# Feed-forward: the second adapter product and the bias, one fp32 matmul as two fp32r matmuls of split values

## The chip, the cores and the metric

The kernel runs on one core of a Trainium2 chip. The metric is the device time of one execution in microseconds. Engines are named as in the profile: PE is TensorE, DVE is VectorE, ACT is ScalarE, POOL is GpSimd, SP is SyncE; a name with a q, such as ACTq, is an instruction of that engine's sequencer, DMA issues above all.

## The reference, cut to what matters

The program has an attention part and a feed-forward part. Only the second is touched. It takes 4096 tokens of 512 features (128 batch entries of 32 tokens), multiplies them with W, adds a bias and a low-rank adapter that is chosen per batch entry, and then multiplies the result with a 4-bit quantised matrix:

```python
base_out = jnp.einsum('bti,oi->bto', x, W) + b
A = lora_As[adapter_mapping]            # 16 columns for each batch entry
Bm = lora_Bs[adapter_mapping]           # 16 rows for each batch entry
lora_h = jnp.einsum('bti,bir->btr', x, A)
lora_out = jnp.einsum('btr,bro->bto', lora_h, Bm)
y = base_out + lora_out * SCALING
...
out = jnp.einsum('bsi,io->bso', y, w) + bias
x = x + out
```

## The kernel before, in words

`ffn_weights` (line 1034 on) folds the quantised matrix into W, into every adapter's second factor and into the bias, so that afterwards one layer is left: x times C, plus h times the chosen rows of B, plus one bias row. C is kept as a high and a low fp32r part (`fc_hi`, `fc_lo`). The folded second factors of all 32 adapters are computed in four blocks, copied by VectorE to `b_out` (line 1158) and stored by SP to the scratch tensor `lora_bf` in device memory (line 1105). The bias row goes into row 64 of each of the four `b_rows` tiles (line 1154).

`feed_forward` (line 1230 on) runs over 32 tiles of 128 tokens, in 16 pairs; a loop turn holds two pairs, that is four tiles, one for each of four buffers (`RING`). Its parts, by engine:

- PE, `turn` (1312): four transposes of a tile's rows `x1`, in fp32, to `xt_ps`. They are put into the middle of the layer of the tile two before.
- ACT, `step` (1366, 1368): copies the transposed tile to `xt` and converts it to `xt_hi`. DVE, `split` (1419): the low part `xt_lo`.
- PE, `adapt` (1324): the first adapter products of the two tiles of a pair, to `h_ps`. DVE, `keep_own` (1430): a mask that keeps each batch entry's own 16 rows, to `h_t`, whose row 64 is ones.
- PE, `layer`: twelve fp32r matmuls of 128x512 (1337 to 1339), and then one fp32 matmul of `h_t` with `b_rows` (1342), which adds the adapter and the bias. It is this matmul that the change replaces. The profile shows it as two rows for each.
- DVE, `finish` (1438): adds x1 and gives `y`.
- ACT's queue, `exchange`: once y is done, issues the load of the x1 rows of the tile four later (1380), the store of y (1375), and one of the four gathers of `b_rows` for the tile four later (`gather`, 1384 and 1385: the slot number is read into a register, and then the rows are loaded).
- SP's queue: the other three gathers of each tile (1268, 1269).
- POOL, `select` (1291): copies the chosen first factors.

Each engine works through its instructions in the order in which the code writes them. Order and waits are written by hand. ACT's order in one pair is: the two steps of the pair, and then the exchanges of the two tiles of the pair before it.

Of the kernel before, what the change touches and what calls it, by code (L numbers as in the profile page):

```python
# [15 lines left out]
F32 = mybir.dt.float32  # L16
F32R = mybir.dt.float32r
F16 = mybir.dt.float16
I32 = mybir.dt.int32
ALU = mybir.AluOpType  # L20
# [3 lines left out]
P = 128  # L24
B, S, D = 128, 32, 512
NTOK = B * S
# [12 lines left out]
R = 16  # L39
# [994 lines left out]
def ffn_weights(nc, t, f, scratch):  # L1034
# [3 lines left out]
    with ExitStack() as ctx:  # L1038
# [16 lines left out]
        lora_bp = sb("lora_bp", [P, 4, D])  # L1055
        bt_hi = sb("bt_hi", [P, 4, 4, P], F32R)
        bt_lo = sb("bt_lo", [P, 4, 4, P], F32R)
        b_out = sb("b_out", [P, 4, D])
        z_ps = [ps(f"z_ps{i}", [P, D]) for i in range(2)]
        sc_ps = [ps(f"sc_ps{i}", [P, D]) for i in range(2)]  # L1060
        turn_ps = [ps(f"bt_ps{i}", [P, 4, P]) for i in range(2)]
# [17 lines left out]
        mul_copied = sem("mul_copied")  # L1079
        c_hi_done = sem("fc_hi_done")  # L1080
        bias_done = sem("bias_done")
        b_stored = f["b_stored"]
        block = ctx.enter_context(nc.Block())
        packed, b_raw, bias = f["packed"], f["b_raw"], f["bias"]
# [2 lines left out]
        @block.sync  # L1087
        def _(sp):
            wv = t["L0_cond2_W"].rearrange("(kk jh j) i -> jh kk j i", jh=2, j=4)
            for jh in range(2):  # L1090
                sp.dma_start(w_raw[jh * HP:(jh + 1) * HP, :, :], wv[jh]).then_inc(w_in, 16)
            sp.dma_start(lora_b[:, :, :], t["L0_cond2_lora_Bs"].rearrange("(m s) r o -> (s r) m o", m=4))\
                .then_inc(lora_in, 16)

            sp.dma_start(f["slots"][:, :], t["itok_B_0_23"].rearrange("(a b) -> a b", a=1)).then_inc(f["const_in"], 16)
            for half in range(2):
                sp.dma_start(f["mask"][64 * half:64 * half + 64, :], t["adapter_mask"]).then_inc(f["const_in"], 16)
            sp.dma_start(f["adapters"][:, :, :], t["L0_cond2_lora_As"].rearrange("s (p k) r -> p s (k r)", k=KB))\
                .then_inc(f["const_in"], 16)
            sp.wait_ge(f["x_stored"], 16 * NC)  # L1100
            for q in range(RING):
                sp.dma_start(f["x1"][q][:, :], x1_rows[q * P:(q + 1) * P, :]).then_inc(f["x1_in"][q], 16)
            for m in range(4):
                sp.wait_ge(mul_copied, 5 + m + 1)
                sp.dma_start(scratch["lora_bf"][m * P:(m + 1) * P, :], b_out[:, m, :]).then_inc(b_stored, 16)

        @block.vector
        def _(dve):
# [42 lines left out]
            dve.wait_ge(mul_copied, 5)  # L1151
            dve.wait_ge(f["rows_zero"], 6)
            for q in range(4):
                ins = nc.vector.tensor_copy(f["b_rows"][q][64:65, :], b_row[64:65, :])
            ins.then_inc(bias_done, 1)
            for m in range(4):
                dve.wait_ge(mul_done, 6 + m)
                nc.vector.tensor_copy(b_out[:, m, :], b_ps[m][:, :]).then_inc(mul_copied, 1)

        @block.scalar  # L1160
        def _(act):
            act.wait_ge(f["raw_in"], 16 * F_LOADS)
            act.wait_ge(w_in, 32)
            nc.scalar.activation(w_hi[:, :, :], w_raw[:, :, :], ACT.Copy).then_inc(w_hi_done, 1)
            act.wait_ge(lora_in, 16)
            for m in range(4):
                nc.scalar.activation(lora_bp[:, m, :].rearrange("s (j jh kk) -> s j jh kk", j=4, jh=2),
                                     lora_b[:, m, :].rearrange("s (kk jh j) -> s j jh kk", jh=2, j=4), ACT.Copy)\
                    .then_inc(b_ordered, 1)
            for m in range(4):  # L1170
                act.wait_ge(bt_turned, m + 1)
                nc.scalar.activation(bt_hi[:, m, :, :], turn_ps[m % 2][:, :, :], ACT.Copy).then_inc(bt_hi_done, 1)
            for k in range(4):
                act.wait_ge(mul_done, k + 1)
                nc.scalar.activation(f["c_hi"][:, k, :], mul_ps[k % 2][:, :], ACT.Copy).then_inc(c_hi_done, 1)

        @block.gpsimd
        def _(pool):

            for q in range(4):  # L1180
                nc.gpsimd.memset(f["b_rows"][q][64:128, :], 0.0).then_inc(f["rows_zero"], 1)
            for q in range(2):
                nc.gpsimd.memset(f["h_t"][q][64:128, :], 0.0).then_inc(f["rows_zero"], 1)
            pool.wait_ge(f["rows_zero"], 6)
            for q in range(2):
                nc.gpsimd.memset(f["h_t"][q][64:65, :], 1.0).then_inc(f["rows_zero"], 1)
            pool.wait_ge(f["rows_zero"], 8)
            pool.wait_ge(w_hi_done, 1)
            nc.gpsimd.tensor_tensor(w_lo[:, :, :], w_raw[:, :, :], w_hi[:, :, :].bitcast(F32), ALU.subtract)\
                .then_inc(w_lo_done, 1)  # L1190
# [39 lines left out]
def feed_forward(nc, t, f, scratch, out):  # L1230

    TURN_AT = 2
    with ExitStack() as ctx:
# [16 lines left out]
        a_ordered = sem("a_ordered")  # L1250
        h_done = sem("h_done")
        h_masked = sem("h_masked")
        f_done = sem("f_done")
        y_done = sem("y_done")
        y_out = [sem(f"y_out{i}") for i in range(RING)]
# [5 lines left out]
        @block.sync  # L1261
        def _(sp):
            sp.wait_ge(const_in, 64)

            def gather(n, q, batches):

                for b in range(batches):
                    s = sp.value_load(slots[0:1, bass.ds(n * BT + b, 1)], min_val=0, max_val=NSLOT - 1)
                    sp.dma_start(f["b_rows"][q][b * R:(b + 1) * R, :], scratch["lora_bf"][bass.ds(s * R, R), :])\
                        .then_inc(b_rows_in[q], 16)  # L1270

            sp.wait_ge(f["b_stored"], 64)
            for q in range(RING):
                gather(q, q, BT)
            with sp.Fori(1, NT // RING) as i:
                for q in range(RING):
                    sp.wait_ge(f_done, RING * i + q - RING + 1)
                    gather(RING * i + q, q, BT - 1)
# [23 lines left out]
        def _(pe):  # L1302
# [25 lines left out]
            def layer(i, q, first, turn_next):  # L1328
                n, p = RING * i + q, q % 2
                pe.wait_ge(xt_lo_done, n + 1)  # L1330
                pe.wait_ge(xt_hi_done, n + 1)
                if not (first and q < 2):
                    pe.wait_ge(y_done, n - 1)
                for k in range(KB):
                    if k == TURN_AT and turn_next:
                        turn(*turn_next)
                    pe.matmul(f_ps[p][:, :], xt_hi[q][:, k, :], f["c_hi"][:, k, :], start=(k == 0), stop=False)  # L1337
                    pe.matmul(f_ps[p][:, :], xt_hi[q][:, k, :], f["c_lo"][:, k, :], start=False, stop=False)  # L1338
                    pe.matmul(f_ps[p][:, :], xt_lo[q][:, k, :], f["c_hi"][:, k, :], start=False, stop=False)  # L1339
                pe.wait_ge(h_masked, n + 1)  # L1340
                pe.wait_ge(b_rows_in[q], 64 * (i + 1))
                pe.matmul(f_ps[p][:, :], f["h_t"][p][:, :], f["b_rows"][q][:, :], start=False, stop=True).then_inc(f_done, 1)  # L1342

            def body(i, first, last=False):

# [14 lines left out]
        def _(act):  # L1360
            def step(i, q, first):
# [5 lines left out]
                act.wait_ge(xt_copied, n + 1)  # L1367
                nc.scalar.activation(xt_hi[q][:, :, :], xt[q][:, :, :], ACT.Copy).then_inc(xt_hi_done, 1)

            def exchange(n, q, load_next=True):  # L1370

                act.wait_ge(y_done, n + 1)
# [9 lines left out]
            def gather(n, q):  # L1382
                b = BT - 1
                s = act.value_load(slots[0:1, bass.ds(n * BT + b, 1)], min_val=0, max_val=NSLOT - 1)
                act.dma_start(f["b_rows"][q][b * R:(b + 1) * R, :], scratch["lora_bf"][bass.ds(s * R, R), :])\
                    .then_inc(b_rows_in[q], 16)

            act.wait_ge(const_in, 64)
# [2 lines left out]
            def body(i, first, last=False):  # L1391

                for m in range(2):
                    step(i, 2 * m, first)
                    step(i, 2 * m + 1, first)
                    if m == 0 and not first:
                        for q in (2, 3):
                            exchange(RING * (i - 1) + q, q)
# [14 lines left out]
        def _(dve):  # L1413
# [8 lines left out]
            def keep_own(i, m, first):  # L1422
# [2 lines left out]
                dve.wait_ge(h_done, pair + 1)  # L1425
                for p in range(2):
                    if not (first and m == 0):
                        dve.wait_ge(f_done, 2 * pair + p - 1)
                    rows = slice(64 * p, 64 * p + 64)
                    nc.vector.tensor_tensor(f["h_t"][p][0:64, :], h_ps[m][rows, :], mask[rows, :], ALU.mult)\  # L1430
                        .then_inc(h_masked, 1)

            def finish(i, q, first):
                n, p = RING * i + q, q % 2
# [24 lines left out]
def build(nc, t, out):  # L1459
    dram = lambda name, shape: nc.dram_tensor(name, shape, F32).ap()  # L1460
    scratch = {
        "q_t0": dram("s_q_t0", [P, NTOK]), "q_t1": dram("s_q_t1", [QR1, NTOK]), "k_t": dram("s_k_t", [P, NTOK]),
        "kc": dram("s_kc", [NTOK, KVR]), "x1": dram("s_x1", [NTOK, D]), "lora_bf": dram("s_lora_bf", [NSLOT * R, D]),
    }
    with ExitStack() as outer:

# [9 lines left out]
        with ExitStack() as ctx:  # L1476
# [8 lines left out]
        sb = lambda name, shape, dt=F32: outer.enter_context(nc.sbuf_tensor(name, shape, dt))  # L1485
        f.update({
            "c_hi": sb("fc_hi", [P, KB, D], F32R), "c_lo": sb("fc_lo", [P, KB, D], F32R),
            "b_rows": [sb(f"b_rows{i}", [P, D]) for i in range(RING)],
            "h_t": [sb(f"h_t{i}", [P, P]) for i in range(2)],
            "slots": sb("slots", [1, B], I32), "mask": sb("mask", [P, P]),  # L1490
            "adapters": sb("adapters", [P, NSLOT, KB * R]),
            "x1": [sb(f"x1_{i}", [P, D]) for i in range(RING)],
# [33 lines left out]
```

## Time and profile before

| what | us |
|---|---|
| median of 3 runs (1185.56 to 1190.02) | 1188.68 |
| the profiled execution, its own time | 1187.71 |
| its span, first to last instruction | 1185.5 |
| PE busy | 1119.1 |
| feed-forward loop, first pair's adapter product to the end of the span | 1029.61 to 1185.5 |

The profile is of one execution, and times in it are counted from the start of its span. A row of the order of time tells start, duration, engine, line, operation and tiles; what stands in brackets is idle time of the engine before it and what ended it. Matmuls overlap, so what a matmul costs is read from the distance of starts. The granted clock is 1.00 where TensorE runs at 2.4 GHz and 0.50 where it runs at 1.2 GHz.

### The profile page before, as it was taken

The numbers are of one execution on the slowest core, as the hardware profiler recorded it, in microseconds if no ns is written. First come the engines' busy times: TensorE is split into PE (matmuls) and PEld (weight loads), VectorE is DVE, ScalarE is ACT, GpSimd is POOL, SyncE is SP. The second block draws the span as 40 slices with busy tenths as digits, with TensorE's granted clock in tenths as the row PEclk, the third lists the DMA queues.
The fourth block names the chain that finished last, engine by engine and source line by source line (L and its number), as shares of the span: only waits on it lengthen the run. The fifth ranks groups of instructions, "written<-read, shape, count | busy, mean of one in ns | idle before, by whom it ended". The sixth has DMA issues, their size and how long they took to land. (4 is left out here: it accounts for less than half of the span.)

```text
span 1185.5 us, 24709 instructions
## 1 busy us (share of the span) xinstructions
PE 1119.1 (94%) x8128; PEld 911.6 (77%) x8128; DVE 676.6 (57%) x1029; ACT 436.0 (37%) x866; POOL 263.9 (22%) x400
## 2 busy tenths in 40 slices
PE   5999975899999999999999999999999985799998
PEld 5888854788778887888888887888788863577776
DVE  2455532766667666676676766766667547333332
ACT  4777752333323333333323332333333313122221
POOL 2112101232222322232222322232223202122210
PEclk9999976899999999999999999999999996899999
DMA  7676712213232232322322323223232226144453
GB/s 204 205 214 222 216 41 82 63 48 99 63 94 80 53 99 56 91 80 66 98 65 70 92 66 95 80 52 98 58 91 80 56 64 162 47 140 135 134 144 111
DMA packets 89544, 118.86 MB, mean 100 GB/s; under 512 B 26651, under 2 KB 42530, under 8 KB 89382
## 3 DMA queue, kind: packets, MB, share of 16 engines
q1 hardware_dynamic: 79974, 101.79, 30.4%
q10 hardware_dynamic: 9536, 16.65, 4.6%
q8 instruction: 17, 0.28, 0.1%
q14 instruction: 17, 0.14, 0.0%
HBM read 60.71 MB, written 24.12 MB: 72 GB/s over the span
## 5 line engine op out<-in xcount | busy, mean ns | idle before, releaser
L914 POOL TENSOR_TENSOR rot<-rot_a,rot_b 128x512 f32<-128x512 f32 x128 | 192.9, 1517 | 612.3 <-DVE rot_b L942 612.3
L805 PE MATMUL o_ps<-n_hi,c_hi 128*128 128x512 f32 x512 | 209.5, 409 | 2.5 <-DVE c_lo L980 2.5
L807 PE MATMUL o_ps<-n_hi,c_lo 128*128 128x512 f32 x512 | 203.1, 397 | 0.0
L806 PE MATMUL o_ps<-n_lo,c_hi 128*128 128x512 f32 x512 | 202.8, 396 | 0.0
L980 DVE TENSOR_TENSOR c_lo<-bank,c_hi 128x1024 fp32r<-128x1024 f32 x64 | 78.4, 1225 | 155.3 <-ACT c_hi L878 155.3
L753 PE MATMUL bank<-q_split,w_hi 128*128 128x256 f32 x512 | 146.0, 285 | 9.2 <-DVE q_split L930 9.2
L754 PE MATMUL bank<-q_split,w_lo 128*128 128x256 f32 x512 | 145.6, 284 | 0.0
L755 PE MATMUL bank<-q_split,w_hi 128*128 128x256 f32 x512 | 145.5, 284 | 0.0
L757 PE MATMUL bank<-q_split,w 128*128 128x256 f32 x512 | 145.5, 284 | 0.0
L756 PE MATMUL bank<-q_split,w 128*128 128x256 f32 x512 | 145.4, 284 | 0.0
L805 PEld LDWEIGHTS o_ps<-n_hi,c_hi 128*128 128x128 f32 x512 | 96.8, 189 | 46.3 <-issue 27.6
L882 ACT ACTIVATE soft<-soft 128x1024 f32<-128x1024 f32 x32 | 34.0, 1061 | 248.2 <-DVE soft L956 248.2
L863 ACT ACTIVATE heads<-bank 64x512 f32<-64x512 f32 x128 | 75.9, 593 | 134.0 <-PE bank L757 134.0
L878 ACT ACTIVATE c_hi<-bank 128x1024 fp32r<-128x1024 f32 x64 | 65.7, 1027 | 139.6 <-PE bank L790 77.2
L807 PEld LDWEIGHTS o_ps<-n_hi,c_lo 128*128 128x128 f32 x512 | 96.8, 189 | 23.0
L806 PEld LDWEIGHTS o_ps<-n_lo,c_hi 128*128 128x128 f32 x512 | 96.9, 189 | 19.1
L753 PEld LDWEIGHTS bank<-q_split,w_hi 128*128 128x128 f32 x512 | 98.9, 193 | 13.1 <-ACT q_split L854 10.9
L754 PEld LDWEIGHTS bank<-q_split,w_lo 128*128 128x128 f32 x512 | 99.1, 194 | 1.4
L755 PEld LDWEIGHTS bank<-q_split,w_hi 128*128 128x128 f32 x512 | 99.0, 193 | 0.0
L756 PEld LDWEIGHTS bank<-q_split,w 128*128 128x128 f32 x512 | 98.9, 193 | 0.0
L757 PEld LDWEIGHTS bank<-q_split,w 128*128 128x128 f32 x512 | 98.8, 193 | 0.0
L942 DVE TENSOR_TENSOR rot_a<-bank,tab 128x512 f32<-128x512 f32 x128 | 85.9, 671 | 21.5 <-PE bank L757 21.3
(146 smaller groups left out, 1886.6 us busy)
## 6 DMA issues: line engine op xcount, KB each, us to landing
heads<-rot SPq DMA_DIRECT2D x512, 64.0 KB, 2.0
x_in<-in_x SPq DMA_DIRECT2D x16, 512.0 KB, 6.0
wo<-in_L_attn_w_o SPq DMA_DIRECT2D x8, 1024.0 KB, 5.6
x_res<-in_x SPq DMA_DIRECT2D x16, 512.0 KB, 4.1
s_x<-x_out SPq DMA_DIRECT2D x16, 512.0 KB, 3.1
out<-y ACTq DMA_DIRECT2D x32, 256.0 KB, 3.2
x<-s_x ACTq DMA_DIRECT2D x28, 256.0 KB, 3.0
b_rows<-s_lora_bf SPq DMA_DIRECT2D x100, 32.0 KB, 2.0
```

The source lines that it names most:

```text
L753: pe.matmul(out, w["w0_hi"][:, cols], q_split[:, 0, :], start=True, stop=False)
L754: pe.matmul(out, w["w0_lo"][:, cols], q_split[:, 0, :], start=False, stop=False)
L755: pe.matmul(out, w["w0_hi"][:, cols], q_split[:, 1, :], start=False, stop=False)
L756: pe.matmul(out, w["w1"][:, cols], q_split[:, 2, :], start=False, stop=False)
L757: mm = pe.matmul(out, w["w1"][:, cols], q_split[:, 3, :], start=False, stop=True)
L805: pe.matmul(o_ps[:, tl, :], c_hi[:, j, toks], w["n_hi"][:, n, :], start=(n == 0), stop=False)
L806: pe.matmul(o_ps[:, tl, :], c_hi[:, j, toks], w["n_lo"][:, n, :], start=False, stop=False)
L807: mm = pe.matmul(o_ps[:, tl, :], c_lo[:, j, toks], w["n_hi"][:, n, :], start=False, stop=(n == 15))
L863: nc.scalar.activation(heads[0:64, 0:4:2, g, :], source[0:64, :, :], ACT.Copy)
L914: nc.gpsimd.tensor_tensor(rot[:, :, g, :], rot_a[g % 2][:, :, :], rot_b[g % 2][:, :, :], ALU.add).then_inc(rope_added, 1)
L942: ins = nc.vector.tensor_tensor(dst[:, :, :], src, tab[:, m, :, :], ALU.mult)
L980: nc.vector.tensor_tensor(view(c_lo), weighed[:, :, tl, :, :], view(c_hi).bitcast(F32), ALU.subtract).then_inc(c_lo_done, 1)
```

## The change

h after the mask (`h_own`, 64 rows) is split in a high fp32r part and the rest. The two are stacked in one stationary tile `h_split` (rows 0 to 63 high, 64 to 127 low). A second tile `h_ones` holds the high part and two rows of ones, rows 64 and 96. The folded factors are split likewise: `lora_bf` now holds a high and a low part of each row, and `b_rows` has two planes. Plane 0 holds the high part twice, in rows 0 to 63 and 64 to 127; plane 1 holds the low part, and in rows 64 and 96 the bias and its residual. One fp32r matmul of `h_split` with plane 0 gives (high + low) times high, and one of `h_ones` with plane 1 gives high times low plus the bias.

To fill these, ACT gets four copies for each pair (`split_h`) and DVE two subtractions; every gather becomes two DMAs (16 rows of 1024 values, and 16 rows of 512 once more), and the stores of `lora_bf` are twice as large. In `ffn_weights` the copies to `b_out` become a copy on ACT and a subtraction on DVE, and the bias gets its residual.

```diff
 ffn_weights, DVE, after the bias row
+            dve.wait_ge(bias_done, 1)
+            for q in range(4):
+                ins = nc.vector.tensor_tensor(f["b_rows"][q][96:97, 1, :], b_row[64:65, :],
+                                              f["b_rows"][q][64:65, 1, :].bitcast(F32), ALU.subtract)
             ins.then_inc(bias_done, 1)
             for m in range(4):
-                dve.wait_ge(mul_done, 6 + m)
-                nc.vector.tensor_copy(b_out[:, m, :], b_ps[m][:, :]).then_inc(mul_copied, 1)
+                dve.wait_ge(b_hi_done, m + 1)
+                nc.vector.tensor_tensor(b_out[:, m, 1, :], b_ps[m][:, :], b_out[:, m, 0, :].bitcast(F32), ALU.subtract)\
+                    .then_inc(mul_copied, 1)
 ffn_weights, ACT, at the end
+            for m in range(4):
+                act.wait_ge(mul_done, 6 + m)
+                nc.scalar.activation(b_out[:, m, 0, :], b_ps[m][:, :], ACT.Copy).then_inc(b_hi_done, 1)
 feed_forward, SP (and ACT's gather likewise)
-                    sp.dma_start(f["b_rows"][q][b * R:(b + 1) * R, :], scratch["lora_bf"][bass.ds(s * R, R), :])\
+                    rows = scratch["lora_bf"][bass.ds(s * R, R), :, :]
+                    sp.dma_start(f["b_rows"][q][b * R:(b + 1) * R, :, :].bitcast(F32), rows).then_inc(b_rows_in[q], 16)
+                    sp.dma_start(f["b_rows"][q][64 + b * R:64 + (b + 1) * R, 0, :].bitcast(F32), rows[:, 0, :])\
                         .then_inc(b_rows_in[q], 16)
 feed_forward, PE, layer
-                pe.wait_ge(h_masked, n + 1)
-                pe.wait_ge(b_rows_in[q], 64 * (i + 1))
-                pe.matmul(f_ps[p][:, :], f["h_t"][p][:, :], f["b_rows"][q][:, :], start=False, stop=True).then_inc(f_done, 1)
+                pe.wait_ge(h_split_done, n + 1)
+                pe.wait_ge(h_ones_done, n + 1)
+                pe.wait_ge(b_rows_in[q], 128 * (i + 1))
+                pe.matmul(f_ps[p][:, :], f["h_split"][p][:, :], f["b_rows"][q][:, 0, :], start=False, stop=False)
+                pe.matmul(f_ps[p][:, :], f["h_ones"][p][:, :], f["b_rows"][q][:, 1, :], start=False, stop=True)\
+                    .then_inc(f_done, 1)
 feed_forward, ACT
+            def split_h(i, m, first):
+
+                pair = 2 * i + m
+                for p in range(2):
+                    act.wait_ge(h_masked, 2 * pair + p + 1)
+                    if not (first and m == 0):
+                        act.wait_ge(f_done, 2 * pair + p - 1)
+                        act.wait_ge(h_split_done, 2 * pair + p - 1)
+                    nc.scalar.activation(f["h_split"][p][0:64, :], f["h_own"][p][:, :], ACT.Copy).then_inc(h_hi_done, 1)
+                    nc.scalar.activation(f["h_ones"][p][0:64, :], f["h_own"][p][:, :], ACT.Copy).then_inc(h_ones_done, 1)
...
                     step(i, 2 * m, first)
                     step(i, 2 * m + 1, first)
+                    split_h(i, m, first)
                     if m == 0 and not first:
                         for q in (2, 3):
                             exchange(RING * (i - 1) + q, q)
 feed_forward, DVE, keep_own
-                    nc.vector.tensor_tensor(f["h_t"][p][0:64, :], h_ps[m][rows, :], mask[rows, :], ALU.mult)\
+                    nc.vector.tensor_tensor(f["h_own"][p][:, :], h_ps[m][rows, :], mask[rows, :], ALU.mult)\
                         .then_inc(h_masked, 1)
+                for p in range(2):
+                    dve.wait_ge(h_hi_done, 2 * pair + p + 1)
+                    nc.vector.tensor_tensor(f["h_split"][p][64:128, :], f["h_own"][p][:, :],
+                                            f["h_split"][p][0:64, :].bitcast(F32), ALU.subtract).then_inc(h_split_done, 1)
```

How the instructions stand on ACT in the second pair of a loop turn, before; `x_0` is the first of the four x1 buffers, and ISA and REGISTER_ALU are register work of the sequencer:

```order
L1366 ACTIVATE xt<-xt_ps 128x512 [waits f_done,x1_turned]
L1368 ACTIVATE xt_hi<-xt 128x512 [waits xt_copied]
L1380 ISA [waits y_done]
L1380 DMA x_0<-s_x 128x512
L1375 ISA
L1375 DMA out<-y 128x512
```

And of the changed kernel, from the same place to the same DMAs:

```order
L1385 ACTIVATE xt<-xt_ps 128x512 [waits f_done,x1_turned]
L1387 ACTIVATE xt_hi<-xt 128x512 [waits xt_copied]
L1393 ISA
L1395 REGISTER_ALU [waits h_masked]
L1397 ACTIVATE h_split<-h_own 64x128 [waits h_split_done,f_done]
L1398 ACTIVATE h_ones<-h_own 64x128
L1393 REGISTER_ALU
L1397 ACTIVATE h_split<-h_own 64x128 [waits h_split_done,f_done,h_masked]
L1398 ACTIVATE h_ones<-h_own 64x128
L1410 ISA [waits y_done]
L1410 DMA x_0<-s_x 128x512
```

The load of x1 stood right behind the conversion `xt_hi`; it now stands behind four copies, two of which wait for the masks of the pair.

One gather on SP in the loop, before:

```order
L1268 ISA
L1268 TENSOR_LOAD slots
L1268 ISA x2
L1269 ISA
L1269 DMA b_rows<-s_lora_bf 16x512
```

And of the changed kernel:

```order
L1282 ISA
L1282 TENSOR_LOAD slots
L1282 ISA x2
L1284 ISA
L1284 DMA b_rows<-s_lora_bf 16x1024
L1285 DMA b_rows<-s_lora_bf 16x512
```

The slot number is read once, and a second DMA follows the first.

## Rows read from the trace of the kernel before

**Rows 1.** Stretches: the loop's steady part; then busy us (instructions) of each engine, granted clock, DMA.
```profile
core 0: us, PE busy (x) PEld busy (x) DVE busy (x) ACT busy (x) POOL busy (x), PEclk, DMA share, GB/s
1041.43:1173.69 132.26, 132.26 (x730) 98.09 (x729) 46.83 (x84) 34.49 (x56) 25.33 (x104) 1.00 0.47 141
```

**Rows 2.** Order of time, PE, one pair: start us, duration us, engine, line, operation, tiles.
```profile
1107.56 1.09 PE L1324 MATMUL h_ps<-xt,lora_a 128*64 128x128 f32 x16
...
1110.08 0.63 PE L1312 MATMUL xt_ps<-ident_f,x 128*128 128x128 f32 x4
...
1111.71 0.40 PE L1339 MATMUL f_ps<-fc_hi,xt_lo 128*128 128x512 f32 x1
...
1111.94 1.02 PE L1342 MATMUL f_ps<-b_rows,h_t 128*128 128x512 f32 x2
...
1113.03 0.40 PE L1338 MATMUL f_ps<-fc_lo,xt_hi 128*128 128x512 f32 x1
...
1114.19 0.63 PE L1312 MATMUL xt_ps<-ident_f,x 128*128 128x128 f32 x4
...
1117.01 1.09 PE L1324 MATMUL h_ps<-xt,lora_a 128*64 128x128 f32 x16
```

**Rows 3.** Order of time, DVE: y of tile A, and the masks of the pair.
```profile
1103.64 0.69 DVE L1438 TENSOR_TENSOR y<-f_ps,x 128x512 f32<-128x512 f32 x1
...
1108.80 0.61 DVE L1430 TENSOR_TENSOR h_t<-h_ps,mask 64x128 f32<-64x128 f32 x2 [0.44 <-PE h_ps L1324]
```

**Rows 4.** Order of time, ACT: the conversion of D, then the loads of E's and F's rows.
```profile
1106.13 0.63 ACT L1368 ACTIVATE xt_hi<-xt 128x512 fp32r<-128x512 f32 x1
1106.37 0.34 ACTq L1380 DMA_DIRECT2D x<-s_x  x1
...
1108.65 0.34 ACTq L1380 DMA_DIRECT2D x<-s_x  x1
```

**Rows 5.** DMA issues by line, KB each, median us to landing; last, line 1380's spread.
```profile
s_x<-x_out SPq DMA_DIRECT2D x16, 512.0 KB, 3.1
...
x<-s_x ACTq DMA_DIRECT2D x28, 256.0 KB, 3.0
...
s_lora_bf<-b_out SPq DMA_DIRECT2D x4, 256.0 KB, 2.0
...
DMA to landing us min/median/max: 2.7/3.0/3.8
```

**Rows 6.** Line 371: duration ns min/median/max of a 64x128 conversion on ACT.
```profile
L371 ACT ACTIVATE hi_tmp<-q x16: 289/300/307, 18.4 to 152.1; 64x128 fp32r<-64x128 f32 x16
```

**Rows 7.** Order of time, SP's queue: two gathers; then two plain loads.
```profile
1108.99 1.49 SPq L1269 DMA_DIRECT2D b_rows<-s_lora_bf  x2
...
1100.64 0.32 SPq L1269 DMA_DIRECT2D b_rows<-s_lora_bf  x1
...
983.90 1.12 SPq L1097 DMA_DIRECT2D mask<-in_adapter_mask  x2
```

**Rows 8.** Order of time: the last b_out on DVE, the first adapter product on PE.
```profile
1021.78 0.69 DVE L1158 COPY b_out<-sc_ps 128x512 f32<-128x512 f32 x1 [1.12 <-PE sc_ps L1226]
...
1029.61 1.98 PE L1324 MATMUL h_ps<-xt,lora_a 128*64 128x128 f32 x16 [4.97 <-POOL lora_a L1291]
```

**Rows 9.** Order of time, PE: first matmuls after an idle time, in brackets, and the next.
```profile
163.75 0.44 PE L280 MATMUL z_ps<-ident_p,z 128*128 128x128 f32 x2 [2.71 <-ACT z L424]
...
223.76 0.77 PE L805 MATMUL o_ps<-n_hi,c_hi 128*128 128x512 f32 x1 [2.52 <-DVE c_lo L980]
224.33 0.63 PE L806 MATMUL o_ps<-n_lo,c_hi 128*128 128x512 f32 x1
224.75 0.63 PE L807 MATMUL o_ps<-n_hi,c_lo 128*128 128x512 f32 x1
...
964.87 1.12 PE L790 MATMUL bank<-probs,latents 32*64 32x256 f32 x32 [3.39 <-DVE probs L972]
```

**Rows 10.** Stretches around those places and the shortest at half clock, columns as in rows 1.
```profile
164.40:188.30 23.90, 14.66 (x58) 10.26 (x56) 4.29 (x8) 4.83 (x12) 1.15 (x1) 0.50 0.20 61
...
222.50:229.30 6.80, 5.54 (x16) 3.96 (x20) 2.34 (x2) 1.02 (x1) 0.00 (x0) 0.50 0.38 93
...
965.00:983.00 18.00, 15.14 (x92) 11.69 (x91) 5.11 (x12) 2.05 (x2) 1.32 (x3) 1.00 0.07 26
...
24.50:27.90 3.40, 3.40 (x13) 3.28 (x14) 0.03 (x1) 1.24 (x3) 1.02 (x6) 0.50 0.11 24
```

More of the change, by code:

```diff
@@ L1057, in ffn_weights @@
         bt_lo = sb("bt_lo", [P, 4, 4, P], F32R)
-        b_out = sb("b_out", [P, 4, D])
+        b_out = sb("b_out", [P, 4, 2, D], F32R)
         z_ps = [ps(f"z_ps{i}", [P, D]) for i in range(2)]
@@ L1081, in ffn_weights @@
         bias_done = sem("bias_done")
+        b_hi_done = sem("b_hi_done")
         b_stored = f["b_stored"]
@@ L1104, in _ @@
                 sp.wait_ge(mul_copied, 5 + m + 1)
-                sp.dma_start(scratch["lora_bf"][m * P:(m + 1) * P, :], b_out[:, m, :]).then_inc(b_stored, 16)
+                sp.dma_start(scratch["lora_bf"][m * P:(m + 1) * P, :, :], b_out[:, m, :, :].bitcast(F32)).then_inc(b_stored, 16)
         @block.vector
@@ L1153, in _ @@
             for q in range(4):
-                ins = nc.vector.tensor_copy(f["b_rows"][q][64:65, :], b_row[64:65, :])
+                ins = nc.vector.tensor_copy(f["b_rows"][q][64:65, 1, :], b_row[64:65, :])
+            ins.then_inc(bias_done, 1)
+            dve.wait_ge(bias_done, 1)
+            for q in range(4):
+                ins = nc.vector.tensor_tensor(f["b_rows"][q][96:97, 1, :], b_row[64:65, :],
+                                              f["b_rows"][q][64:65, 1, :].bitcast(F32), ALU.subtract)
             ins.then_inc(bias_done, 1)
             for m in range(4):
-                dve.wait_ge(mul_done, 6 + m)
-                nc.vector.tensor_copy(b_out[:, m, :], b_ps[m][:, :]).then_inc(mul_copied, 1)
+                dve.wait_ge(b_hi_done, m + 1)
+                nc.vector.tensor_tensor(b_out[:, m, 1, :], b_ps[m][:, :], b_out[:, m, 0, :].bitcast(F32), ALU.subtract)\
+                    .then_inc(mul_copied, 1)
         @block.scalar
@@ L1180, in _ @@
             for q in range(4):
-                nc.gpsimd.memset(f["b_rows"][q][64:128, :], 0.0).then_inc(f["rows_zero"], 1)
+                nc.gpsimd.memset(f["b_rows"][q][64:128, 1, :].bitcast(F32), 0.0).then_inc(f["rows_zero"], 1)
             for q in range(2):
-                nc.gpsimd.memset(f["h_t"][q][64:128, :], 0.0).then_inc(f["rows_zero"], 1)
+                nc.gpsimd.memset(f["h_ones"][q][64:128, :].bitcast(F32), 0.0).then_inc(f["rows_zero"], 1)
             pool.wait_ge(f["rows_zero"], 6)
             for q in range(2):
-                nc.gpsimd.memset(f["h_t"][q][64:65, :], 1.0).then_inc(f["rows_zero"], 1)
-            pool.wait_ge(f["rows_zero"], 8)
+                for one in (64, 96):
+                    nc.gpsimd.memset(f["h_ones"][q][one:one + 1, :].bitcast(F32), 1.0).then_inc(f["rows_zero"], 1)
+            pool.wait_ge(f["rows_zero"], 10)
             pool.wait_ge(w_hi_done, 1)
@@ L1252, in feed_forward @@
         h_masked = sem("h_masked")
+        h_hi_done = sem("h_hi_done")
+        h_ones_done = sem("h_ones_done")
+        h_split_done = sem("h_split_done")
         f_done = sem("f_done")
@@ L1384, in gather @@
                 s = act.value_load(slots[0:1, bass.ds(n * BT + b, 1)], min_val=0, max_val=NSLOT - 1)
-                act.dma_start(f["b_rows"][q][b * R:(b + 1) * R, :], scratch["lora_bf"][bass.ds(s * R, R), :])\
+                rows = scratch["lora_bf"][bass.ds(s * R, R), :, :]
+                act.dma_start(f["b_rows"][q][b * R:(b + 1) * R, :, :].bitcast(F32), rows).then_inc(b_rows_in[q], 16)
+                act.dma_start(f["b_rows"][q][64 + b * R:64 + (b + 1) * R, 0, :].bitcast(F32), rows[:, 0, :])\
                     .then_inc(b_rows_in[q], 16)
@@ L1427, in keep_own @@
                     if not (first and m == 0):
-                        dve.wait_ge(f_done, 2 * pair + p - 1)
+                        dve.wait_ge(h_split_done, 2 * pair + p - 1)
+                        dve.wait_ge(h_ones_done, 2 * pair + p - 1)
                     rows = slice(64 * p, 64 * p + 64)
-                    nc.vector.tensor_tensor(f["h_t"][p][0:64, :], h_ps[m][rows, :], mask[rows, :], ALU.mult)\
+                    nc.vector.tensor_tensor(f["h_own"][p][:, :], h_ps[m][rows, :], mask[rows, :], ALU.mult)\
                         .then_inc(h_masked, 1)
+                for p in range(2):
+                    dve.wait_ge(h_hi_done, 2 * pair + p + 1)
+                    nc.vector.tensor_tensor(f["h_split"][p][64:128, :], f["h_own"][p][:, :],
+                                            f["h_split"][p][0:64, :].bitcast(F32), ALU.subtract).then_inc(h_split_done, 1)
             def finish(i, q, first):
@@ L1462, in build @@
         "q_t0": dram("s_q_t0", [P, NTOK]), "q_t1": dram("s_q_t1", [QR1, NTOK]), "k_t": dram("s_k_t", [P, NTOK]),
-        "kc": dram("s_kc", [NTOK, KVR]), "x1": dram("s_x1", [NTOK, D]), "lora_bf": dram("s_lora_bf", [NSLOT * R, D]),
+        "kc": dram("s_kc", [NTOK, KVR]), "x1": dram("s_x1", [NTOK, D]),
+        "lora_bf": nc.dram_tensor("s_lora_bf", [NSLOT * R, 2, D], F32).ap(),
     }
@@ L1487, in build @@
             "c_hi": sb("fc_hi", [P, KB, D], F32R), "c_lo": sb("fc_lo", [P, KB, D], F32R),
-            "b_rows": [sb(f"b_rows{i}", [P, D]) for i in range(RING)],
-            "h_t": [sb(f"h_t{i}", [P, P]) for i in range(2)],
+            "b_rows": [sb(f"b_rows{i}", [P, 2, D], F32R) for i in range(RING)],
+            "h_own": [sb(f"h_own{i}", [64, P]) for i in range(2)],
+            "h_split": [sb(f"h_split{i}", [P, P], F32R) for i in range(2)],
+            "h_ones": [sb(f"h_ones{i}", [P, P], F32R) for i in range(2)],
             "slots": sb("slots", [1, B], I32), "mask": sb("mask", [P, P]),
```

## The prediction

> **What bounds the kernel now.** I read the stretches first, then the order of time inside one pair of tiles, then the queues of the engines that feed it.
>
> In the feed-forward loop TensorE is busy in 132.26 of 132.26 us at the full clock [rows 1]. No other engine holds it there, so the time of the loop is TensorE's own work. The loop runs over 16 pairs of 128-row tiles. One pair takes 9.45 us, from the first adapter product at 1107.56 to the next at 1117.01 [rows 2]. I call the pair that begins at 1107.56 C and D, the pair before it A and B, the pair after it E and F, and count time t from 1107.56. There are four x1 buffers, so A's buffer is filled again with E's rows.
>
> Inside the pair [rows 2]: E's four transposes begin at t = 2.52, in the middle of C's layer, and F's at 6.63, in the middle of D's. The fp32 adapter product of C begins at 4.38. The matmul after the next starts 1.09 later, and an ordinary fp32r matmul follows the one before it by 0.23 (1111.71 to 1111.94), so the fp32 product holds the array for 1.09 - 0.23 = 0.86 us.
>
> ScalarE's queue goes in order. A's y starts at 1103.64 and takes 0.69 [rows 3], so E's rows could be loaded from 1104.33 on. The load (x<-s_x) leaves at 1106.37, 0.24 behind the start of the second conversion of D's tile at 1106.13 [rows 4]. It lands 3.0 us later in the median, 2.7 to 3.8 [rows 5], so near 1109.4. The transposes of E want it at 1110.08. The slack today is 0.7 us.
>
> **The change, part by part.**
>
> *TensorE.* One fp32 product of 0.86 becomes two fp32r products of 0.23: 0.40 less for each tile, 32 x 0.40 = 12.8 us in all, and all of it is on the path today.
>
> *The split of h.* The masks run on VectorE from t = 1.24 to 1.85 [rows 3]. Behind each come two copies on ScalarE, four in all; the same form (64x128 f32 to fp32r) took 0.30 each [rows 6]. Then two subtractions of 64x128 on VectorE, priced as a mask, 0.3 each. The last lands near t = 3.2; C's product wants it at 4.38, so the values themselves cost nothing.
>
> *Where the copies stand.* They come into ScalarE's queue behind D's conversion and ahead of the load of E's rows. The load used to leave at t = -1.19, before the pair began. Now it leaves only when the queue has passed the copies, and these wait for the masks, which wait for the pair's own adapter product. The second mask ends at 1.85. If the queue runs on as soon as the last wait is over, the load leaves at about 2.2; if each copy must first have begun, at 1.85 + 3 x 0.30 + 0.1 = 2.8. I take 2.4, since the load left 0.24 behind a conversion that was still running [rows 4]. With 3.0 to land it is there at 5.4; E's transposes want it at 2.52. TensorE waits there 2.9 us in every pair, with nothing else in its queue that it may do.
>
> *The new pair.* From the start of E's transposes to the next pair is 1117.01 - 1110.08 = 6.93 us today, and 6.93 - 2 x 0.40 = 6.13 then. The pair becomes 5.4 + 6.13 = 11.53 instead of 9.45: 2.08 more, with the saving already in it. Tiles 0 to 3 are loaded ahead on SP's queue, and the last pair transposes nothing, so pairs 1 to 14 wait: 14 x 2.08 = +29.1 us. The two others keep their saving: 2 x -0.8 = -1.6.
>
> *Next in line behind this wait.* F's load leaves 2.28 behind E's [rows 4] plus one more DMA issue (0.34 in its row), so at t = 5.0, and lands at 8.0. F's transposes come 4.1 - 0.4 = 3.7 behind E's, at 9.1: covered. ScalarE's exchanges end near 7.6 and E's conversion follows; E's layer needs it only after 12. VectorE's queue holds C's y behind E's low part, both done by 10.5, before anyone asks.
>
> *SP's gathers.* Two gathers take 1.49 with a last issue of 0.32 [rows 7], so one is 1.17; the extra DMA adds between 0.32 and the 0.8 at which two plain loads follow each other there [rows 7]. Three gathers a tile then take 4.5 to 5.9 us, against 5.8 for half a pair: covered, only just at the upper end.
>
> *The start.* The last part of b_out ends at 1022.47 [rows 8]; now a copy on ScalarE (0.63, as the conversion [rows 4]) comes first and a subtraction (0.69, as the copy today) behind it, 0.7 later in all. ScalarE's first tile and the gathers wait for the stores, which grow from 256 to 512 KB: 2.0 to 3.1 us by the nearest rows [rows 5]. The first sixteen gathers also take 16 more issues. Between 0.7 and 5, I take +2.0, since the first pair waits on GpSimd's selection until 1029.61 anyway [rows 8]. The bias residual, GpSimd's four one-row memsets and the split of b_out's earlier parts lie under TensorE's products: nothing, or 0.7 each if that cover went.
>
> Sum without the clock: 29.1 - 1.6 + 2.0 = +29.5 us.
>
> *The clock.* TensorE would now stand still nearly 2.9 us in each pair. At the full level (2.4 GHz) this trace has three places with an idle time of 2.5 to 3.4 us: the 2.71 before 163.75 and the 2.52 before 223.76 [rows 9] came with half clock (1.2 GHz) from 164.40 and 222.50 on [rows 10]; the 3.39 before 964.87 did not, and 965 to 983 ran at 1.00. Two of three, so I count 9 of the 14 pairs. At half clock a matmul follows the last by 0.42 (224.33 to 224.75 [rows 9]) instead of 0.23, so 45% of the busy time there is lost: 5.54 x 0.45 = 2.5 us in the stretch at 222.50, and 3.40 x 0.45 = 1.5 in the shortest one, at 24.50 [rows 10]. I take 2.0: 9 x 2.0 = +18 us. The Trainium skill, "TensorE: Matmul & The Clock Gate", section "HAM oscillation — how this bites in real kernels", says that a loop which waits for a DMA in every turn can begin every turn's matmuls at the throttled clock. By that all 14 pairs would pay, 14 x 2.0 = 28 instead of 18; the third rival below prices it from the rows.
>
> Total: 29.5 + 18 = +47.5 us. The profiled execution took 1187.71 us in all, 1.0 under the median of 1188.68, and the sum is made against it: 1187.7 + 47.5 = **1235 us**.
>
> **The rivals.**
>
> *The wait, but the clock holds.* For it: the idle time of 3.39 us that left the clock alone, and matmuls on both sides of each wait. Against: two of three places. 1187.7 + 29.5 = 1217 us.
>
> *The load does not wait (faster).* If DMAs in ScalarE's queue overtake the waiting copies, or the copies were passed before t = -0.5, E's rows are there at 2.5 and only the saving is left: 1187.7 - 12.8 + 2.0 = 1177 us. The point that decides is a load that leaves 3.0 us before t = 2.52. Against it: the load that left 2.0 us after its y was ready, right behind ScalarE's conversion [rows 3, 4].
>
> *Half clock in every pair.* For it: matmuls that resume after a wait, as at 223.76, ran 5.54 us at half clock before it rose. 1187.7 + 29.5 + 14 x 2.5 = 1252 us.
>
> **How the numbers follow.** Half clock in part of the pairs: 0.52. Clock holds: 0.23. Every pair: 0.13. The load does not wait: 0.08. A remainder of 0.04 has the load leave early enough that wait and saving nearly cancel. The low end is the held clock with a load that leaves at 2.2 and lands in 2.7: a pair of 5.0 + 6.13, 14 x 1.6 = 22, so 1210. The high end is every pair at half clock, 1253. This leaves out the faster case, the remainder and a little at either end. A measurement of this kernel can tell about 0.5% (6 us) from no change. Slower by more than that: 0.90; faster: 0.08; the same: 0.02.
>
> **What the changed profile would show.** The adapter products as two fp32r rows of about 0.4 each, 0.46 us on the array. E's transposes with a wait of nearly 3 us whose end is the load of x1, in pairs 1 to 14, and the load about 2.4 us into its pair, behind the four copies. A pair of 11.5 us where the clock is full and 13 to 14 where it fell. F's transposes without a wait. If the load leaves before the copies, or the pair is under 9.45 us, the main step is wrong; if the granted clock stays at 1.00 through the loop, only the last term is; if TensorE waits at the adapter products instead, SP's gathers have become the bound.

## The result, and the profile after

The changed kernel takes 1232.33 us in the median of 4 runs (1231.29 to 1234.8), against 1187.12 us for the kernel before in its 4. The ratio is 1.0378, with a 95% interval of 1.0345 to 1.0411: slower. The prediction was 1235 us, 1210 to 1253. The profiled execution has a span of 1229.5 us, 44.0 more than before.

The stretches of the changed kernel: the loop, its second pair, a pair at full clock, the pair after it, and the part of that pair in which the clock was down. Columns are as in rows 1.

```profile
1040.00:1218.50 178.50, 139.18 (x728) 106.57 (x722) 53.33 (x112) 47.17 (x112) 24.61 (x104) 0.91 0.51 148
1039.69:1053.21 13.52, 9.47 (x54) 6.69 (x53) 3.92 (x8) 3.37 (x8) 2.16 (x9) 1.00 0.52 151
1053.21:1065.02 11.81, 9.18 (x54) 6.85 (x53) 3.91 (x8) 3.37 (x8) 1.89 (x8) 1.00 0.53 160
1065.02:1078.14 13.12, 10.46 (x53) 8.11 (x52) 3.50 (x8) 3.37 (x8) 1.89 (x8) 0.87 0.50 149
1070.80:1074.20 3.40, 3.40 (x11) 2.73 (x11) 0.00 (x0) 1.23 (x2) 0.71 (x3) 0.50 0.85 274
```

Where TensorE filled the whole of the loop before [rows 1], it is now busy 139.18 of 178.50 us. A pair took 9.45 us [rows 2]; the two in the middle rows take 11.81 and 13.12, and in the latter the granted clock is 0.87 on average, because it was 0.50 for 3.40 us.

The waits in the loop: who waited for whom, us in total, times, longest.

```profile
PE xt_ps L1328 <- DMA x<-s_x: 38.1, 15, 3.1
ACT h_split L1397 <- DVE h_own L1464: 32.3, 14, 3.5
```

TensorE waited 38.1 us for the loads of x1, ahead of the transposes: 2.1 to 3.1 us in each of the pairs 1 to 14, and once more, for 0.83 us, in the second pair. ScalarE waited 14 times for the masks. Pairs are counted from 0, so the second pair is pair 1.

One pair of the changed kernel in order of time, TensorE first:

```profile
1053.21 1.09 PE L1340 MATMUL h_ps<-xt,lora_a 128*64 128x128 f32 x16
...
1055.52 0.39 PE L1355 MATMUL f_ps<-fc_hi,xt_lo 128*128 128x512 f32 x1
1058.46 0.75 PE L1328 MATMUL xt_ps<-ident_f,x 128*128 128x128 f32 x4 [2.56 <-DMA x<-s_x]
...
1060.44 0.40 PE L1359 MATMUL f_ps<-b_rows,h_split 128*128 128x512 f32 x1
1060.67 0.39 PE L1360 MATMUL f_ps<-b_rows,h_ones 128*128 128x512 f32 x1
...
1062.28 0.63 PE L1328 MATMUL xt_ps<-ident_f,x 128*128 128x128 f32 x4
...
1065.02 1.09 PE L1340 MATMUL h_ps<-xt,lora_a 128*64 128x128 f32 x16
```

And what ScalarE and VectorE do in the same pair:

```profile
1054.52 0.61 DVE L1464 TENSOR_TENSOR h_own<-h_ps,mask 64x128 f32<-64x128 f32 x2 [0.51 <-PE h_ps L1340]
```

```profile
1054.97 0.31 ACT L1397 ACTIVATE h_split<-h_own 64x128 fp32r<-64x128 f32 x1 [3.52 <-DVE h_own L1464]
1055.19 0.29 ACT L1398 ACTIVATE h_ones<-h_own 64x128 fp32r<-64x128 f32 x1
1055.39 0.29 ACT L1397 ACTIVATE h_split<-h_own 64x128 fp32r<-64x128 f32 x1
1055.46 0.37 ACTq L1410 DMA_DIRECT2D x<-s_x  x1
```

The first copy waits for the mask, and the load stands behind the copies in ScalarE's queue. In the trace it leaves at 1055.46, while the third copy is running and before the fourth starts at 1055.59: it is the wait for the masks that holds it back, and not the time of the copies. It leaves 2.25 us after the pair's start at 1053.21; before, it left 1.19 ahead of it [rows 2, 4]. The transposes start at 1058.46, 5.25 after the start, against 2.52 before, with 2.56 us of idle time whose end is the load. The two split products follow the twelve matmuls at 0.23 each (1060.44, 1060.67), where one fp32 product held the array for 0.86 [rows 2]. F's transposes at 1062.28 wait for nothing.

### The profile page after: what moved, and what is told of

Its sections match the earlier page's. It is cut to its first block and busy times, and to the rows that moved or that the text cites. A ratio compares the mean times of both kernels' runs of the same rounds, so it can differ in the third digit from the quotient of the medians.

```text
span 1229.5 us, 25194 instructions
## 1 busy us (share of the span) xinstructions
PE 1122.7 (91%) x8128; PEld 917.5 (75%) x8128; DVE 686.9 (56%) x1065; ACT 452.2 (37%) x934; POOL 265.3 (22%) x402
```

## The experiments

Seven kernels were run. Pair lengths below are distances from one pair's first adapter product to the next.

**The wait alone, without the split.** The kernel before, with one line added: ScalarE waits for the masks ahead of its exchanges. The split, its copies and its doubled gathers are absent.

```diff
                     step(i, 2 * m, first)
                     step(i, 2 * m + 1, first)
+                    act.wait_ge(h_masked, 2 * (2 * i + m) + 2)
```

> The kernel before, with the fp32 product, no copies and single gathers, and one wait added: ScalarE waits for both masks of the pair ahead of the exchanges. Theory: the load leaves about 2.1 us into its pair, lands at 5.1 and E's transposes start at 5.2, so a pair is 5.2 + 6.93 = 12.1 us instead of 9.45, 14 x 2.7 = +37, and half clock in about 9 pairs adds 9 x 1.6 = 14: about 1238 us (1222 to 1250). Rival (the split product, its copies or its gathers cost the time, not the load's place): 1187 to 1195 us.

Measured: 1246.45 us, ratio to the kernel before 1.0500 (1.0460 to 1.0541). The theory holds, near the upper end of its range: the place of the load alone makes the kernel slower, and by more than the change does, since the fp32 product is still there and the clock fell in more pairs. One pair, and the two stretches of a pair at full clock and one of those where it fell:

```profile
1068.95 1.09 PE L1324 MATMUL h_ps<-xt,lora_a 128*64 128x128 f32 x16
...
1074.31 0.91 PE L1312 MATMUL xt_ps<-ident_f,x 128*128 128x128 f32 x3 [2.68 <-DMA x<-s_x]
```

```profile
1043.30:1055.14 11.84, 9.71 (x53) 6.92 (x52) 3.34 (x6) 2.46 (x4) 2.02 (x8) 1.00 0.41 124
1068.95:1082.89 13.94, 11.26 (x53) 8.17 (x52) 3.33 (x6) 2.46 (x4) 2.27 (x8) 0.88 0.32 94
```

The load leaves 2.02 us into this pair (1070.97) with no copy ahead of it, and the idle time of 2.68 us ends with the load, as in the changed kernel. What I expected too little of is the clock: it fell in 13 of the 14 pairs that wait (all but pair 1), not in 9, and those pairs take 13.4 to 13.9 us.

**The wait filled.** The changed kernel, with work that nobody reads in the place of most of the idle time.

```diff
                     if k == TURN_AT and turn_next:
+                        if p == 0 and not (first and q == 0):
+                            for _ in range(10):
+                                pe.matmul(spare_ps[:, :], xt_hi[q][:, 0, :], f["c_hi"][:, 0, :], start=True, stop=True)
                         turn(*turn_next)
```

> The changed kernel with ten more 128x512 fp32r matmuls into a PSUM tile that nobody reads, put ahead of the first tile's transposes in each pair that waits, 10 x 0.23 = 2.3 us of work inside an idle time of 2.5 to 3.1. Theory (the wait and the clock are two costs): the loads leave and land as before, the granted clock stays at 1.00 through the loop, every pair takes 11.4 to 11.8 us, and 9 x 1.6 = 14.6 us go: about 1218 us (1214 to 1222). Rival (pairs of 13 us have another cause than the clock, such as a later landing): 1229 us or more, and pairs of 13 us remain.

Measured: 1219.33 us, ratio 1.0296 (1.0254 to 1.0338), 13.0 us under the changed kernel with 10 more matmuls in every waiting pair. The loads still end the wait, but of 2.66 us at the same place only 0.32 is left, and the clock stays at 1.00 through all the pairs that wait. The first row is of the changed kernel, the rest is of this one:

```profile
1070.37 0.93 PE L1328 MATMUL xt_ps<-ident_f,x 128*128 128x128 f32 x4 [2.66 <-DMA x<-s_x]
```

```profile
1067.50 2.43 PE L1355 MATMUL spare_ps<-fc_hi,xt_hi 128*128 128x512 f32 x10
1070.25 0.74 PE L1329 MATMUL xt_ps<-ident_f,x 128*128 128x128 f32 x4 [0.32 <-DMA x<-s_x]
```

```profile
1040.00:1203.80 163.80, 156.96 (x868) 122.50 (x862) 53.21 (x112) 47.27 (x112) 24.78 (x104) 1.00 0.57 162
```

Every pair from the third on takes 11.4 to 11.9 us, none 13. So the wait and the clock are two costs. The clock's is 13.0 us by the medians; measured against the kernel before, which was run again beside each of the two, it is 11.7 (45.2 over against 33.5), and between the two profiled spans 14.7.

**One DMA for each gather.** The changed kernel without the second DMA, on SP and on ScalarE; the product of h's low part with the high factors is left out.

```diff
                     sp.dma_start(f["b_rows"][q][b * R:(b + 1) * R, :, :].bitcast(F32), rows).then_inc(b_rows_in[q], 16)
-                    sp.dma_start(f["b_rows"][q][64 + b * R:64 + (b + 1) * R, 0, :].bitcast(F32), rows[:, 0, :])\
-                        .then_inc(b_rows_in[q], 16)
```

> The changed kernel without the second DMA of each gather; rows 64 to 127 of plane 0 are zero, so the product of h's low part with the high factors is left out. Theory: the loads stay behind the copies, the wait in each pair stays near 2.6 us, pairs of 11.5 and 13 us; only the second pair's wait for gathers and some of F's lateness go, so 1225 to 1231 us. Rival (the doubled gathers crowd the DMA queues and make the loads land late, or SP binds): at least half of the 45 us goes, 1210 us or less.

Measured: 1229.36 us, ratio 1.0385 (1.0338 to 1.0432), as expected; 3 us under the changed kernel by the medians, which the runs do not tell from no change, as the ratios (1.0385 and 1.0378) are alike. In the profiled execution the waits are as before, the clock fell in ten pairs, and the second pair shrinks from 13.52 to 11.22 us. The doubled gathers alone are not what made the kernel slower.

**The loads ahead of the copies.** The changed kernel with ScalarE's order altered.

```diff
                     step(i, 2 * m, first)
                     step(i, 2 * m + 1, first)
+                    if m == 0 and not first:
+                        for q in (2, 3):
+                            load_early(RING * (i - 1) + q, q)
+                    if m == 1:
+                        for q in (0, 1):
+                            load_early(RING * i + q, q, not last)
                     split_h(i, m, first)
...
+            def load_early(n, q, load_next=True):
+
+                act.wait_ge(y_done, n + 1)
+                if load_next:
+                    load(n + RING, q)
```

> The changed kernel with one thing moved: on ScalarE the two x1 loads of an exchange stand ahead of the four copies, the stores of y and the gathers stay behind them. Theory (the loads are late because they stand behind copies that wait for the masks, and the idle time brings half clock on top): no wait of TensorE at the transposes, granted clock 1.00 through the loop, no pair of 13 us. What is left to bind is SP's queue: its gathers follow each other by 1.63 us in the changed kernel (1079.71 to 1081.34), three for each tile are 4.9, so a pair takes 9.8 at most and the time is 1180 to 1195 us. Rival (the copies, subtractions and doubled gathers themselves cost the time, wherever the loads stand): 1225 us or more, pairs of 11.5 and over.

Measured: 1205.44 us, ratio 1.0174 (1.0135 to 1.0213). Part of the theory holds: one wait at the transposes is left in the whole loop (1.25 us), and in the pairs 2 to 14 the clock is at 1.00. Pair 1 still takes 12.92 us, with a wait of 2.48 for gathered rows and a granted clock of 0.87. And the time is 10 us over the upper end of what I expected: the pairs 2 to 14 take 10.1 to 11.8 us, not 9.8 at most. SP's queue shows why:

```profile
1105.81 0.32 SPq L1284 DMA_DIRECT2D b_rows<-s_lora_bf  x1
...
1111.09 0.32 SPq L1284 DMA_DIRECT2D b_rows<-s_lora_bf  x1
...
1113.25 0.32 SPq L1284 DMA_DIRECT2D b_rows<-s_lora_bf  x1
1113.67 0.36 SPq L1285 DMA_DIRECT2D b_rows<-s_lora_bf  x1
1114.90 0.32 SPq L1284 DMA_DIRECT2D b_rows<-s_lora_bf  x1
1115.32 0.36 SPq L1285 DMA_DIRECT2D b_rows<-s_lora_bf  x1
1116.53 0.32 SPq L1284 DMA_DIRECT2D b_rows<-s_lora_bf  x1
...
1118.24 0.32 SPq L1284 DMA_DIRECT2D b_rows<-s_lora_bf  x1
```

```profile
1113.52 0.47 PE L1359 MATMUL f_ps<-b_rows,h_split 128*128 128x512 f32 x1 [0.80 <-DMA b_rows<-s_lora_bf]
...
1120.05 0.50 PE L1359 MATMUL f_ps<-b_rows,h_split 128*128 128x512 f32 x1 [1.17 <-DMA b_rows<-s_lora_bf]
```

The trace shows no wait of SP there. It issues a gather in 1.63 us (1114.90 to 1116.53) and some in over 2 (1111.09 to 1113.25), where it took 1.17 before [rows 7]. Six of them, as many as a pair has, take 10.7 us (1105.81 to 1116.53), and TensorE waits for the rows ahead of the split product (19.7 us in 23 waits between 1060 and 1200). The doubled gathers look like a second bound that the late loads had hidden; the next run tests it.

**Both at once, without the product.** Loads ahead, and one DMA for each gather; left out as above.

> The changed kernel with the loads ahead of the copies and without the second DMA of each gather; left out is the product of h's low part with the high factors (rows 64 to 127 of plane 0 are zero). Theory (two things together cost the gain: the place of the loads, and behind it SP's doubled gathers): TensorE waits for nothing in the loop, clock 1.00, a pair is 9.45 - 2 x 0.40 = 8.65 us, and with about 1.8 us more before the first pair the time is 1186 - 12.8 + 1.8 = 1175 us (1171 to 1180). Rival (ScalarE's queue with four copies and the late stores and gathers binds next): pairs of 9.2 us or more, 1184 us and over.

Measured: 1181.89 us in 10 runs (1176.68 to 1184.19), ratio 0.9959 (0.9940 to 0.9977). Faster than the kernel before, by 0.4%, and 24 us under the run with the loads ahead alone, so the doubled gathers were the second bound. But it lies between the theory's range and the rival's: pairs 1 to 13 take 8.6 to 9.3 us, pair 14 takes 9.68, and seven of them wait 0.2 to 0.8 us for a load. The profiled execution is the fastest of the ten. Of this kernel, ScalarE and VectorE in one pair:

```profile
1061.02 0.34 ACTq L1417 DMA_DIRECT2D b_rows<-s_lora_bf  x1
1061.80 0.60 ACT L1383 ACTIVATE xt<-xt_ps 128x512 f32<-128x512 f32 x1 [3.12 <-PE f_ps L1358]
1062.43 0.63 ACT L1385 ACTIVATE xt_hi<-xt 128x512 fp32r<-128x512 f32 x1
...
1064.79 1.54 ACTq L1411 DMA_DIRECT2D x<-s_x  x2
```

```profile
1063.19 0.69 DVE L1458 TENSOR_TENSOR xt_lo<-xt,xt_hi 128x512 fp32r<-128x512 f32 x1 [4.38 <-ACT xt_hi L1385]
1063.91 0.69 DVE L1482 TENSOR_TENSOR y<-f_ps,x 128x512 f32<-128x512 f32 x1
```

The stores and gathers now stand behind the copies, so the conversion of the next tile begins only at 1061.80, behind the gather at 1061.02. The product that the brackets of that row name is not what released it: in the code, `step` waits for the product of the tile four earlier, which was long done. VectorE's low part waits for the conversion, y stands behind the low part, and the load waits for y: it leaves at 1064.79. This chain is read from the trace and the code; no run takes it apart.

**The whole computation again, two ways.** One DMA for each gather; VectorE copies the high factors to rows 64 to 127 on the chip.

```diff
+                for p in range(2):
+                    q = 2 * m + p
+                    dve.wait_ge(b_rows_in[q], 64 * (i + 1))
+                    nc.vector.tensor_copy(f["b_rows"][q][64:128, 0, :], f["b_rows"][q][0:64, 0, :].bitcast(F32))\
+                        .then_inc(b_doubled, 1)
```

The first has the loads ahead of ScalarE's copies, as above:

> The whole computation: loads ahead of the copies, one DMA for each gather, and the second copy of the high factors made on the chip by VectorE (one 64x512 copy for each tile, behind the subtractions). Theory: VectorE has room (3.36 of 9.45 us busy in a pair before), so the pairs stay at 8.65 us and the time is that of the run without the product, 1175 us (1171 to 1180). Rival (VectorE's longer queue delays the masks or y): pairs of 9.2 us or more, 1184 us and over.

Measured: 1180.54 us, ratio 0.9935 (0.9910 to 0.9959), half a us over the theory's range; pairs of 8.63 to 9.3 us.

The second has the four copies on VectorE, and leaves ScalarE's order as it was before the change:

```diff
-                    split_h(i, m, first)
...
+                    dve.wait_ge(h_masked, 2 * pair + p + 1)
+                    if not (first and m == 0):
+                        dve.wait_ge(f_done, 2 * pair + p - 1)
+                    nc.vector.tensor_copy(f["h_split"][p][0:64, :], f["h_own"][p][:, :]).then_inc(h_hi_done, 1)
+                    nc.vector.tensor_copy(f["h_ones"][p][0:64, :], f["h_own"][p][:, :]).then_inc(h_ones_done, 1)
```

> The whole computation, other way round: the four copies stand on VectorE instead of ScalarE, so ScalarE's order is that of the kernel before, with one DMA for each gather and the on-chip copy as in the run beside it. Theory: no load stands behind a mask any more, pairs of 8.65 us, 1175 us (1171 to 1182). Rival (it is the split itself, wherever its copies stand, that makes TensorE wait): pairs of 9.45 us or more, 1187 us and over.

Measured: 1176.86 us (1176.53 to 1179.34), ratio 0.9919 (0.9900 to 0.9938): the split product does give its gain, once no load stands behind a mask and no gather is doubled. Twelve of the fourteen pairs after the first take 8.6 to 8.8 us. A long stretch and one pair:

```profile
1070.58:1165.95 95.37, 95.28 (x574) 76.85 (x573) 56.84 (x155) 27.09 (x44) 22.19 (x80) 1.00 0.63 184
1087.82:1096.45 8.63, 8.63 (x54) 7.01 (x53) 5.33 (x15) 2.46 (x4) 2.21 (x8) 1.00 0.62 189
```

```profile
1087.04 0.34 ACTq L1398 DMA_DIRECT2D x<-s_x  x1
```

TensorE is busy throughout this stretch again, and the load leaves 0.78 us ahead of its pair. By the median this is the fastest of the kernels tried; its interval overlaps that of the run before it (0.9910 to 0.9959).

## Why the time came out near the prediction, and which steps were off

| step | predicted us | measured in the profiled execution us |
|---|---|---|
| waits with the saving in them, pairs 1 to 14, clock apart | 14 x 2.08 = 29.1 | 13 x 2.15 + 4.1 = 32.0 |
| half clock | 9 x 2.0 = 18 | 9 x 1.62 = 14.6 |
| first and last pair | -1.6 | -1.5 |
| the start | +2.0 | +1.8 |
| attention part, not a term | 0 | -2.9 |
| sum | 47.5 | 44.0 |

The start is measured from the last attention matmul to the first adapter product (51.67 us against 49.87), the last pair up to the end of the span. The main mechanism was right, the wait for the load and the clock behind it; that the sum came so close is in part luck. The waits were 2.9 us over and the clock 3.4 under, and without the attention part, which nothing in the change touches, the sum would have been 46.9.

- **The wait.** Four of the pairs 2 to 14 kept the full clock: 11.81, 11.54, 11.39 and 11.66 us, 11.60 on average, against 11.53 predicted. Two small errors nearly cancel in it: the transposes start 5.22 us into these pairs, not 5.4, and the rest of the pair takes 6.38, not 6.13. In the pairs 1 to 14 the load left after 1.8 to 2.3 us, not 2.4, and the transposes began 2.9 to 3.7 us later, where 3.0 was taken. The run with only the wait added to the kernel before, and the runs that move the loads or the copies, show that the place of the load is the cause.
- **The second pair** was under-priced at 2.08: it takes 13.52 us at full clock, 4.1 over before. Its product waited 1.11 us for gathered rows and its second transposes 0.83 for their load:

```profile
1052.57 0.47 PE L1359 MATMUL f_ps<-b_rows,h_split 128*128 128x512 f32 x1 [1.11 <-DMA b_rows<-s_lora_bf]
```

  With one DMA for each gather that pair took 11.22. The cover that I called enough for the gathers was not enough here.
- **The clock.** It fell in nine of the waiting pairs, each time for 3.4 us, and those nine take 13.22 us on average, 1.62 more than the four. Of the 1.62, 0.24 stands ahead of the transposes, which start later in these pairs (5.46 against 5.22), and 1.38 behind them. The number of pairs was the predicted one, and that is luck: it was taken from three places of the attention part, and the kernel before with the added wait lost the clock in 13 of 14. The price of 2.0 was too high; the lower bound of 1.5, from the shortest stretch at half clock [rows 10], was the nearer row. By the Trainium skill, "TensorE: Matmul & The Clock Gate", section "HAM oscillation — how this bites in real kernels", a loop that waits for a DMA in each turn can start every turn throttled. The traces agree in part: the changed kernel did so in 9 of 14 waiting pairs, the kernel before with the added wait in 13 of 14. The price of the clock is also measured by itself: 13.0 us by the filled wait, against 14.6 in the table.
- **SP's gathers** were covered, as predicted, outside the second pair, but only because the pairs had grown. Taken at 4.5 to 5.9 us for a tile, three of them measured 5.4 in the run with the loads ahead (10.72 for six), so a pair's six take longer than the 8.65 us pair that the product alone would give. My second rival, the faster one, priced at 1177 us what is left when the load does not wait; in the changed kernel it could not have come, since with the loads ahead these gathers held it at 1205. The prediction did not say so.
- **The low end of the range** has a slip: 2.2 and 2.7 make 4.9, not 5.0. The 14 x 1.6 beside it goes with 4.9, so 1210 stands.
- **The attention part** ended 2.9 us earlier in this execution than in the one before (976.86 against 979.74 for the start of its last matmul). No line of it was changed, and in the nine profiled executions of all kernels this start lies between 974.37 and 982.22. A difference of this size between two executions belongs to the sum and to no step. The loop alone, from the first adapter product to the end of the span, took 155.9 us before and 201.0 after, 198.5 with one gather, 186.3 with the filled wait, 177.0 with the loads ahead, 146.8 with both, and 147.0 and 144.2 in the two whole computations, in one execution each.

## What to carry to other kernels

Before adding an instruction to a queue, look at what stands behind it, DMA issues above all: a copy of 0.3 us that waits for a late value delayed the load behind it by 3.4 us, and the load had 0.7 us to spare. When one wait is removed, look for the one underneath: here the doubled gathers gave back 3 us at most when taken out alone and 24 when the loads were already early (1205.44 against 1181.89). In this kernel, work of this kind did best on VectorE, which issues no DMAs here.

## What had not been expected of the hardware

Ten matmuls whose result nobody reads made the kernel 13 us faster (1232.33 to 1219.33): with them in the place of the idle time of 2.5 to 3.1 us in front of the transposes, the clock did not fall. The idle time did not always let it fall: nine times of thirteen from the third pair on in the changed kernel, thirteen of thirteen in the kernel before with the wait added. Its length alone does not decide it: in the changed kernel the clock held after 2.65 us (at 1109.98) and fell after 2.50 (at 1083.32). What decides it is open; these runs do not tell.

On ScalarE, the four copies follow each other by 0.2 us although one takes 0.29 to 0.31, and the load's DMA left at 1055.46 while the third was still running and the fourth had not begun.
